# Head maxima copied by ScalarE, tile entries loaded in a later slot, and a reordered beginning

### Which function is being tuned?

```python
def xattn(x_to, x_from, Wq, bq, Wk, bk, Wv, bv, Wo, bo):
    q = einsum('btf,hfd->bhtd', x_to, Wq) + bq[None, :, None, :]
    k = einsum('bsf,hfd->bhsd', x_from, Wk) + bk[None, :, None, :]
    v = einsum('bsf,hfd->bhsd', x_from, Wv) + bv[None, :, None, :]
    attn = softmax(einsum('bhtd,bhsd->bhts', q, k) / sqrt(16), axis=-1)
    out = einsum('bhts,bhsd->bhtd', attn, v)
    return concat_heads(out) @ Wo.T + bo

def ffn(x, gate_kernel, w0, w1, wo):
    w, idx = top_k(einsum('ble,en->bln', x, gate_kernel), 2)
    weights = scatter(softmax(w), idx)                       # zero for the other experts
    mid = silu(einsum('ble,neh->blnh', x, w0)) * einsum('ble,neh->blnh', x, w1)
    return einsum('blne,bln->ble', einsum('blnh,nhe->blne', mid, wo), weights)

x = x + tanh(g_xattn[0]) * xattn(layernorm(x), ctx_1024, ...)
x = x + tanh(g_ffn[0]) * ffn(layernorm(x), ...)
```

### What does the change do?

The copy of the turned maxima moves from VectorE to ScalarE, and the max matmuls read 48 rows of a stack, no longer 64, so that the old maxima are not in them and nothing is added back. The entry loads of the first eight expert tiles move in SyncE's list from 8.2 slots behind a router step (slot 53.0) to just behind the last placing of maxima (slot 57.15), the first four gathers from slot 54.8 to 59.0. In the beginning TensorE turns the identity 24 times into a spare bank before its first unit; half of the six DMAs of each first stack is issued by ScalarE's queue; and the maxima of group 1 are spread from slot -0.25 to 1.2 where they were from -0.6 to 0.5, so that 4 of them, not 10, stand ahead of the first scores.

```diff
--- before.py
+++ after.py
@@ -15,6 +15,7 @@
 EPS = 1e-5
 WSCALE = 16.0
 PACE = 9
+RUNNING = 24
 MSCALE = 256.0
 
 
@@ -264,7 +265,7 @@
             if q == 0:
                 return -0.9, -0.8
             if q == 1:
-                return -0.6, 0.5
+                return -0.25, 1.2
             return TT * q - 7.5, TT * q - 3.5
 
         def placed_slot(q):
@@ -313,7 +314,7 @@
 
         def copied(unit):
 
-            return unit[0] in ("xt", "at", "xt2")
+            return unit[0] in ("xt", "at", "xt2", "mt")
 
         turn = {u: len([v for v in order[:n] if copied(v) == copied(u)]) for n, u in enumerate(order)}
 
@@ -339,6 +340,14 @@
         def part_stage(n):
 
             return stage[:, 2 * (n % 2):2 * (n % 2) + 2, :, :].rearrange("p a k n -> p (a k n)")
+
+        def stack_parts(t, g, r):
+
+            i = 2 * g + r
+            for o, part in enumerate(((0, 0, 1), (0, 1, 0))[t]):
+                rows = slice(64 * r + DH * o, 64 * r + DH * (o + 1))
+                to = QS[rows, 2 * g:2 * g + 2, :] if t == 0 else KS[rows, 2 * g:2 * g + 2, :]
+                yield to, nat[DH * i:DH * i + DH, t, part, :, :]
 
         block = ctx.enter_context(nc.Block())
 
@@ -369,12 +378,9 @@
                     sp.wait_ge(*(s_qpad, 2) if t == 0 else (s_kpad, 2))
                 if g == 0:
                     emptied(sp, "qk"[t], b, 1)
-                for r in range(2):
-                    i = 2 * g + r
-                    for o, part in enumerate(((0, 0, 1), (0, 1, 0))[t]):
-                        rows = slice(64 * r + DH * o, 64 * r + DH * (o + 1))
-                        to = QS[rows, 2 * g:2 * g + 2, :] if t == 0 else KS[rows, 2 * g:2 * g + 2, :]
-                        sp.dma_start(to, nat[DH * i:DH * i + DH, t, part, :, :]).then_inc(s_stack[g], 16)
+                for r in range(1 if (b, g) == (0, 0) else 2):
+                    for to, rows in stack_parts(t, g, r):
+                        sp.dma_start(to, rows).then_inc(s_stack[g], 16)
 
             def stack_keys(b, g):
                 stack(1, b, g)
@@ -445,7 +451,7 @@
                     jobs.append((when, 0.5, stack_queries, b, g))
 
                     jobs.append((placed_slot(q) if q else -4.2, 1, maxima, b, g))
-            jobs.append((rank_slot(1) + 8.2, 4, first_entries, B - 1, 0))
+            jobs.append((placed_slot(NG * B - 1) + 0.05, 4, first_entries, B - 1, 0))
             jobs.append((rank_slot(B - 2) + 4, 4, next_entries, B - 1, 0))
             for _, _, job, b, g in sorted(jobs, key=lambda j: (j[0], j[1], j[3], j[4])):
                 job(b, g)
@@ -579,7 +585,7 @@
                 if b < B - 1:
                     for n in range(2 * TT):
                         jobs.append((rank_slot(b) + (0.3 + 0.01 * n if b == B - 2 else 0.7 + 0.9 * n), 3, place_early_choice, 2 * TT * b + n))
-            jobs.append((rank_slot(1) + 10, 4, first_gathers, NX))
+            jobs.append((rank_slot(B - 2) + 0.2, 4, first_gathers, NX))
             for _, _, job, arg in sorted(jobs, key=lambda j: j[0:2]):
                 job(arg)
 
@@ -638,6 +644,12 @@
             def copy_unit(u):
 
                 act.wait_ge(s_fill, number[u] + 1)
+                if u[0] == "mt":
+                    if u[1]:
+                        act.wait_ge(s_mrow[u[2]], 32 * u[1])
+                    nc.scalar.activation(mrow[:, u[2], :], WB[0:G, number[u] % NB, :], ACT.Copy,
+                                         scale=1.0 / MSCALE).then_inc(s_copied, 1)
+                    return
                 nc.scalar.activation(turned[:, u[2], :], WB[:, (number[u] % NB if number[u] < LATE else 0), :], ACT.Copy).then_inc(s_copied, 1)
 
             def copy_units(units):
@@ -665,9 +677,19 @@
             scale_weights(1, s_wk)
             first_deviation(0, TT)
             scale_weights(0, s_wq)
-            copy_units(first_units)
+            def first_stack(t):
+
+                act.wait_ge(*(s_qpad, 2) if t == 0 else (s_kpad, 2))
+                emptied(act, "qk"[t], 0, 1)
+                for to, rows in stack_parts(t, 0, 1):
+                    act.dma_start(to, rows).then_inc(s_stack[0], 16)
+
+            copy_units([u for u in first_units if u[0] == "xt"])
+            first_stack(1)
+            first_stack(0)
             act.wait_ge(s_small, 16 * 4)
             nc.scalar.activation(tg[:, :], gains[:, :], ACT.Tanh).then_inc(s_tanh, 1)
+            copy_units([u for u in first_units if u[0] != "xt"])
             first_deviation(TT, TILES)
             act.wait_ge(s_zero, 16 * 3)
             parts = {high_slot(n): n for n in range(3 * NE)}
@@ -991,17 +1013,6 @@
                     _, _, g, tt, j = u
                     last = nc.vector.reduce_max(mx[:, g % 2, tt, (j % 2) * 2 + j // 2:(j % 2) * 2 + j // 2 + 1],
                                                 src, AX_X)
-                elif kind == "mt":
-                    g = u[2]
-                    if b:
-                        dve.wait_ge(s_mrow[g], 32 * b)
-                    if b:
-
-                        last = nc.vector.scalar_tensor_tensor(out=mrow[:, g, :], in0=src[0:G, :],
-                                                              scalar=1.0 / MSCALE, in1=mrow[:, g, :],
-                                                              op0=ALU.mult, op1=ALU.add)
-                    else:
-                        last = nc.vector.tensor_scalar(mrow[:, g, :], src[0:G, :], 1.0 / MSCALE, None, ALU.mult)
                 elif kind == "ot":
                     g = u[2]
                     o = src.rearrange("p (t j w) -> p t j w", t=TT, j=G)
@@ -1153,7 +1164,7 @@
                     if (tt, j) == (0, 0):
                         pe.wait_ge(s_stack[g], 16 * 12 * (b + 1))
                     r, pair = j % 2, 2 * g + j // 2
-                    head = slice(64 * r, 64 * (r + 1))
+                    head = slice(64 * r, 64 * r + KS_ROWS)
                     last = nc.tensor.matmul(dst, QS[head, pair, P * tt:P * (tt + 1)],
                                             KS[head, pair, :], start=True, stop=True)
                 elif kind == "mt":
@@ -1231,6 +1242,8 @@
 
             pe.wait_ge(s_ident, 1)
             pe.wait_ge(s_pz, 1)
+            for n in range(RUNNING):
+                nc.tensor.transpose(WB[:, NB - 1, P * (n % 4):P * (n % 4 + 1)], ident[:, :], ident[:, :])
             for u in first_units:
                 unit(u)
             scores(0)
```

### Where does the old version spend its time?

The page is one execution under the profiler, slowest core; times in us unless marked ns, Lnnn a source line. Parts: engine busy times, 40 slices in busy tenths (PEclk is TensorE's granted clock), DMA queues, the critical chain, the costliest instruction groups (busy, mean ns, idle before and its releaser), DMA issues.

```text
span 542.3 us, 9106 instructions
## 1 busy us (share of the span) xinstructions
PE 460.4 (85%) x2730; PEld 217.2 (40%) x2730; DVE 390.5 (72%) x887; ACT 258.3 (48%) x323; POOL 225.8 (42%) x186
## 2 busy tenths in 40 slices
PE   3777998889988689978898497899979999999992
PEld 1411223222334122433123132566655666666661
DVE  8789787998778888798887654676864666555551
ACT  2203676985675784876577477232311222222220
POOL 6402252442322366232345206243554666755433
PEclk9955999999989899999689889999999999999997
DMA  8423114331344141234130211234244444444322
GB/s 270 127 80 87 50 42 128 116 107 40 92 109 146 54 107 41 61 116 129 24 102 2 72 47 8 24 82 95 20 41 41 61 62 77 63 66 70 50 30 30
DMA packets 33694, 40.23 MB, mean 74 GB/s; under 512 B 12625, under 2 KB 25745, under 8 KB 33649
## 3 DMA queue, kind: packets, MB, share of 16 engines
q0 software_dynamic: 12544, 24.95, 22.2%
q1 hardware_dynamic: 21104, 14.71, 10.7%
HBM read 23.25 MB, written 10.02 MB: 61 GB/s over the span
## 4 chain that ended last, share of the span: by engine, by line
PE 46%; DVE 24%; issue 10%; DMA 10%; POOL 4%; SPq 2%; ACT 2%; POOLq 1%; ACTq 0%
DVE mx L992 12%; PE PV L1228 7%; PE WB L1142 6%; DMA out<-E,filled 5%; PE WB L1157 4%; PE SC L1114 4%; PE SC L1115 3%; PE SC L1116 3%; PE SC L1214 2%; PE WB L1178 2%; DVE xn L776 2%; PE WB L1168 2%; DMA entry_by_slot<-entry,slot 2%; DVE nat L977 2%; PE WB L1280 2%
## 5 line engine op out<-in xcount | busy, mean ns | idle before, releaser
L992 DVE TENSOR_REDUCE mx<-WB 128x1 f32<-128x512 f32 x256 | 161.3, 682 | 26.8 <-PE WB L1157 25.9
L682 ACT ACTIVATE E<-SC 128x1024 f32<-128x1024 f32 x128 | 125.6, 1023 | 68.3 <-PE SC L1214 67.8
L511 POOL TENSOR_TENSOR WE<-stage,WE 128x1024 f16<-128x1024 f32 x24 | 51.0, 2124 | 138.7 <-ACT stage L654 138.7
L1157 PE MATMUL WB<-KS,QS 64*128 64x512 f16 x256 | 78.5, 424 | 27.9 <-DVE mx L992 21.0
L596 POOL DMA_INDIRECT out<-E,filled x39 | 61.8, 1584 | 71.0 <-ACT E L712 39.5
L1228 PE MATMUL PV<-E,V 128*17 128x512 f32 x512 | 72.5, 640 | 1.2 <-ACT E L682 0.8
L1062 DVE CAST nat<-WB 128x256 f16<-128x256 f32 x39 | 16.5, 424 | 69.8 <-PE WB L1259 68.0
L705 ACT ACTIVATE E<-SC 128x512 f32<-128x512 f32 x39 | 23.3, 597 | 89.6 <-PE SC L1116 89.6
L1214 PE MATMUL SC<-QS,KS 64*128 64x512 f16 x256 | 58.5, 401 | 8.4 <-DMA QS<-small 6.1
L1157 PEld LDWEIGHTS WB<-KS,QS 64*128 64x128 f16 x256 | 18.0, 95 | 118.3 <-DVE mx L992 76.2
L1114 PE MATMUL SC<-WE,nat 128*128 x156 | 59.3, 380 | 3.3 <-DVE nat L1064 1.7
(11 more groups left out here) (151 smaller groups left out, 719.9 us busy)
## 6 DMA issues: line engine op xcount, KB each, us to landing
stage<-in_w POOLq DMA_DIRECT2D x16, 512.0 KB, 4.2
stage<-in_wo POOLq DMA_DIRECT2D x8, 512.0 KB, 4.4
KS<-nat SPq DMA_DIRECT2D x96, 32.0 KB, 2.3
QS<-nat SPq DMA_DIRECT2D x96, 32.0 KB, 2.0
c<-in_ctxT POOLq DMA_DIRECT2D x4, 512.0 KB, 5.9
out<-X SPq DMA_DIRECT2D x4, 512.0 KB, 3.5
rows_by_token<-xn SPq DMA_DIRECT2D x4, 512.0 KB, 4.4
X<-in_x SPq DMA_DIRECT2D x1, 1536.0 KB, 10.9
```

The source lines that it names most:

```text
L511: nc.gpsimd.tensor_tensor(WE[:, e, 2 * m + 1, :], part_stage(n), WE[:, e, 2 * m, :], ALU.subtract).then_inc(s_wsplit, 1)
L682: nc.scalar.activation(E[:, n % 4, :, :], SC[:, n % 2, :, :], ACT.Exp, scale=SCORE_SCALE).then_inc(s_exp, 1)
L992: last = nc.vector.reduce_max(mx[:, g % 2, tt, (j % 2) * 2 + j // 2:(j % 2) * 2 + j // 2 + 1], src, AX_X)
L1157: last = nc.tensor.matmul(dst, QS[head, pair, P * tt:P * (tt + 1)], KS[head, pair, :], start=True, stop=True)
```

### What were the times without the change?

| | us |
|---|---|
| median of 3 runs | 543.68 (543.03 to 545.16) |
| profiled execution, its own time | 544.08 |
| its span in the trace | 542.3 |

### What was expected?

The attention before the experts was taken as a chain of TensorE and VectorE, so cuts carry through. Terms 7 + 0.8 + 1.9 + 0.5 + 2.5 = 12.7 us, lowered to 11.7 for other waits, gave 532.0 us, range 526.5 to 538.0.

### Faster or slower?

New time over old: 1.0061, so slower.

The changed kernel takes 548.03 us (median of 20 runs), the kernel before 544.57 us (20 runs): a ratio of 1.0061, with a 95% interval of 1.0044 to 1.0079. It is slower by 3.3 us; 12 us less were forecast. The profiled execution took 548.88 us, with a span of 547.1 us.

A forecast was written before the change was run, and what follows sets the result against it.

The forecast's parts named there:

- scores sooner move work rather than remove it: 0.5 us: At the first scores, with fewer maxima of group 1 ahead of them: starting sooner mostly moves work, 0.5 us saved.
- SyncE's queue: Before group 14's maxima: entry loads moved behind the last maxima remove TensorE's 6.06 us wait, plus 1 us estimated: 7 us.
- The copies of the maxima: VectorE's chain: first copy and its wait leave, 1.9 us; other fifteen cut a quarter of TensorE's 21.0 us wait, 2.5 us.
- The spare turns: Beginning: first key projections reach the later pace, up to 2.6 us, but only the query projections' 0.79 us wait counted: 0.8 us.
- The strongest way to the other side: First expert tile: late entries and gathers give back the 7 us, TensorE starts cold, waits about 8 us more: 547 us, unlikely.

### Why was the prediction wrong?

The prediction was 532.0 us, 12 us faster; the kernel became slower by 3.3 us (ratio 1.0061, 1.0044 to 1.0079).

**The main cause** of the slower time is the term that was put down as "scores sooner move work rather than remove it: 0.5 us". The new spread of the second head group's maxima begins at slot -0.25, and VectorE's second deviation step (for the norm of the later batches) is tied to that same slot, so it came to stand ahead of every one of them. VectorE reduced no maxima from 37.8 to 43.4 us, TensorE idled 3.90 us at 40 us, and its clock was granted at the lower level (1.2 GHz) until 64 us, 9 us longer than before; from 52 to 64 us it did 36 matmuls, 53 before. With the old spread put back alone the ratio fell from 1.0061 to 1.0010 (0.9978 to 1.0043); with the new spread kept and only the step moved behind four maxima it fell to 1.0015 (0.9978 to 1.0052). Either is 2.5 to 2.8 us of 544. Putting the old spread back where VectorE copies the maxima took the ratio from 1.0082 to 0.9972, 6.0 us. The prediction checked what moves between slots on TensorE and not what other engines' steps hang on the same slot numbers.

This decides the sign, but not the whole distance: of the 15 us between forecast and measurement about 3 lie here. The rest lies in gains that did not come, about 5 us of them in the next term.

**SyncE's queue: 7 us forecast.** SyncE loads the token entries of the first expert tiles, and the maxima behind these loads came late. That mechanism was right, the size was not. The 6.06 us wait for the maxima is gone, and the traces show 4.8 us won at that group in the changed kernel, 5.1 where the entries were moved alone. In the median, moving them alone gave a ratio of 0.9962 (0.9931 to 0.9992), that is 2.0 us, at most 3.7. The wait itself was taken for the gain, and 1 us was added for the clock. What eats the rest in the typical run is not settled.

**The copies of the maxima: 1.9 + 2.5 us forecast.** The first copy and its wait did leave the path: the first scores began 1.9 us sooner behind the first reduction with ScalarE's copy than with VectorE's, with either spread (15.99 and 17.86 us, 17.17 and 19.03). At the first group's output copy 1.1 to 1.4 us of it were left. The other fifteen gave little on the path: from the third group's output to the thirteenth's the changed kernel took 188.3 us, 189.2 with VectorE's copy and 187.9 before. They brought a new wait instead. ScalarE hands the maxima on about 0.26 us later against the weight loads, SyncE's stack transfers end behind a 512 KB load, and TensorE waits 4.02 us (1.22 before) and goes on at half pace: 5.3 us lost between the second and the third group's output (20.5 us, 15.3 before). That wait was 2.44 to 4.02 us in the four traces with ScalarE's copy, and 1.01 to 1.22 us in the four where VectorE copied, the kernel before among them. The load was issued 0.68 to 1.36 us ahead of the end of the stack issues in the first four and 0.18 to 0.36 us in the others; how 0.26 us grow to that much was not traced to the end. In the time, undoing the copy was not clear of zero: 1.0010 to 0.9972 with the old spread, 1.0061 to 1.0082 with the new one. So it is shown as a mechanism, not as a priced cost.

**The spare turns: 0.8 us forecast.** They did what was forecast to the key projections (3.70 us for 6.29). Not foreseen was that the query projections behind them took 5.40 us in some executions and 3.70 in others of the same beginning; without the turns they took 3.67 or 3.68. The first reduction began at 26.71 us without the turns, and with them at 26.48 at best and 28.11 to 28.18 in the slower ones. Without the turns the ratio was 1.0047 (1.0013 to 1.0082), not distinguishable from 1.0061: worth about nothing.

**The range** (526.5 to 538.0) and the chance of 0.92 rested on adding up gains of separate places. Each part was read from a stretch in which the next limit, a wait of another engine or the clock, was not looked for. "The strongest way to the other side", late entries at the experts, did not happen: the experts took 208.2 us, 207.9 before. That its 547 us lies near the measured time is chance.

### What carries over to other kernels?

When units of work are moved in a list that several engines read, look up every step that is tied to the same position, on all engines: here one norm step kept its number while the work around it moved, and that decided the outcome. Work that feeds the next engine, laid between two steps of one norm, had hidden ScalarE's root and GpSimd's addition; without it both lay open. Do not take a wait on the critical path for the gain of its removal: here 6.06 us of wait were worth 4.8 to 5.1 us in the traces and 2.0 us in the medians. A gap in TensorE's work should be priced with the slower matmuls behind it: 3.90 us idle went with half pace until 64 us instead of 55.

### What did the runs show of the hardware?

- A profile can show TensorE busy without a gap while its clock is at the lower level: from 52 to 64 us of the changed kernel it was busy 12.00 of 12 us at a granted clock of 0.50, and the level rose only near 64 us, while in the old kernel it rose near 55 us, in a stretch where TensorE was busy 11.13 of 12 us.
- Executions of the same beginning differed: with the same 24 spare turns the eight query projections took 5.40 us (two kernels), 5.33 (one) and 3.70 (two); in the three traces without the turns they took 3.67 or 3.68. The granted clock was 0.53 from 16 to 18 us in the changed kernel and 1.00 where they took 3.70 (old spread). The Trainium skill, "TensorE: Matmul & The Clock Gate", Part 1, says that how many matmuls run at the lower level at a kernel's start varies from run to run. These traces vary too, but at 16 us, behind eight projections that ran at full pace in four of the five, so they do not bear the page's sentence out as it stands.
- A short VectorE instruction can be held by GpSimd: a product of two 128x12 tiles in SBUF took 1.03 us (41.50 to 42.53) while GpSimd's addition ran from 40.17 to 42.50 us, 2.16 us (42.25 to 44.41) in the kernel with VectorE's copy, where the addition ran from 42.05 to 44.38 us, and 0.17 us in the kernel before, where the two did not meet. The Trainium skill, "SBUF — State Buffer", "SBUF: two separate sides", describes a port pair that the two share, one of them fully blocked while the other's instruction lasts; these rows agree.
- TensorE waited longer for six 32 KB transfers of SyncE's queue the further a 512 KB load of GpSimd's queue was issued ahead of the end of their issues: with 0.18 to 0.36 us it waited 1.01 to 1.22 us, with 0.68 us 2.44, and with 0.96 to 1.36 us 3.71 to 4.02.
- Each table load of ScalarE from 36 to 345 us took 1.28 us in all eight traces, as the Trainium skill, "ScalarE: Activation LUTs", "What ACT_TABLE_LOAD costs", states (about 1283 ns). Behind the copy of the maxima it lay on VectorE's path.
